# The masked products transposed by VectorE in 32x32 blocks and by DMAs through memory, in a gated block with experts

### Which function is being tuned?

```python
xn = _layernorm(x, axis=-1)

# gated branch, K_FACTOR = 0.5
s = silu(einsum('bsh,ih->bsi', xn, w_gate))
k = int(K_FACTOR * I)
_, idx = top_k(-abs(s), k)
s = s with the k entries of least magnitude of each row set to 0
s = s * einsum('bsh,ih->bsi', xn, w_up)
s = einsum('bsi,hi->bsh', s, w_down)

# 16 experts of inner width 128, two for each token by a grouped router,
# and one shared expert of inner width 256
y = sum over the chosen experts of gate * ((silu(xt @ w1 + b1) * (xt @ w2 + b2)) @ w3 + b3)
z = silu(xt @ sw1 + sb1) * (xt @ sw2 + sb2) @ sw3 + sb3
g = silu(y + z)
out = x + s * g
```

### Which lines change?

VectorE transposes each 32x32 block of the masked product in place. A tile then goes to a DRAM tensor, `turned`, by four DMAs (one for each group of 32 rows), which put block (q, c) at rows 32c and columns 32q. Two DMAs read it back with the columns of `s` on partitions, over the region of `s` that tiles 0 to 2 held, in two buffers. ScalarE and VectorE take high and low parts from there, no longer from PSUM. The eleven TensorE transposes of each tile are gone.

```diff
+        turned = nc.dram_tensor("turned", [NT * I, P], F32).ap()
...
+        turned_back = lambda t: s[:].rearrange("p t n -> p (t n)")[:, t % 2 * IC * P:(t % 2 + 1) * IC * P]
...
+            def store_turned(t):
+
+                sp.wait_ge(S["s_turned"], t + 1)
+                rows = turned[t * I:(t + 1) * I, :]
+                for q in range(0, P, BLOCK):
+                    sp.dma_start(rows[:, q:q + BLOCK].rearrange("(c a) b -> a c b", a=BLOCK),
+                                 s[q:q + BLOCK, t, :].rearrange("p (c b) -> p c b", b=BLOCK)
+                                 ).then_inc(turned_stored[t % 4], 16)
+
+            def load_turned(t):
+
+                for done in ((t, t + 1) if t < 2 else (t,)):
+                    sp.wait_ge(turned_stored[done % 4], 64 * (done // 4 + 1))
+                if t >= 2:
+                    sp.wait_ge(S["sdT_split"], 3 * (t - 1))
+                whole = (IC - 1) * P
+                sp.dma_start(turned_back(t)[:, 0:whole].rearrange("p (k m) -> p k m", m=P),
+                             turned[t * I:t * I + whole, :].rearrange("(k p) m -> p k m", p=P)
+                             ).then_inc(turned_loaded[t % 2], 16)
+                sp.dma_start(turned_back(t)[0:I_LAST, whole:], turned[t * I + whole:(t + 1) * I, :]
+                             ).then_inc(turned_loaded[t % 2], 16)
...
                 if j == 1:
                     load_down_part(2)
                     load_down_part(3)
+                if 11 <= j < 14:
+                    store_turned(j - 11)
+                elif j >= 14:
+                    load_turned(j - 14)
...
+            for t in range(3, 6):
+                store_turned(t)
+            load_turned(2)
             for t in range(NT):
                 if t == NT - 1:
                     break
                 sp.wait_ge(S["o_ready"], t + 1)
                 sp.dma_start(out[t * P:(t + 1) * P, :], o_sb[:, t % 2, :]).then_inc(out_stored[t % 2], 16)
+                if t < 2:
+                    store_turned(t + 6)
+                if t + 3 < NT:
+                    load_turned(t + 3)
...
             def product_high(t):
+                act.wait_ge(turned_loaded[t % 2], 32 * (t // 2 + 1))
+                if t >= 2:
+                    act.wait_ge(S["down_psum"], t - 1)
                 for q in range(3):
-                    n = min(4, IC - 4 * q)
-                    act.wait_ge(S["sdT_psum"], 3 * t + q + 1)
-                    if q == 0 and t >= 2:
-                        act.wait_ge(S["down_psum"], t - 1)
-                    nc.scalar.activation(sdT_high[:, t % 2, 4 * q * P:(4 * q + n) * P],
-                                         bank[q][:, 0:n * P], ACT.Copy).then_inc(S["sdT_high_ready"], 1)
+                    cols = slice(4 * q * P, min(4 * q + 4, IC) * P)
+                    nc.scalar.activation(sdT_high[:, t % 2, cols], turned_back(t)[:, cols], ACT.Copy
+                                         ).then_inc(S["sdT_high_ready"], 1)
...
+            def turn_blocks(t):
+
+                dve.wait_ge(S["s_masked"], t + 1)
+                dve.wait_ge(S["su_ready"], (t + 1) * NP_)
+                V.transpose(s[:, t, :], s[:, t, :]).then_inc(S["s_turned"], 1)
...
             for j in range(5 + HALF, FULL):
                 mul_h(j, j % 2)
                 for k in LOW_AFTER[j]:
                     low_down(k)
+                if j < 15:
+                    turn_blocks(j - 9)
...
-                    V.tensor_tensor(sdT_low[:, t % 2, cols], bank[q][:, 0:n * P],
+                    V.tensor_tensor(sdT_low[:, t % 2, cols], turned_back(t)[:, cols],
                                     sdT_high[:, t % 2, cols].bitcast(F32), ALU.subtract).then_inc(S["sdT_split"], 1)
...
                 mix_experts(t)
+                if t < 2:
+                    turn_blocks(6 + t)
                 if t < NT - 1:
                     finish(t)
...
-            def transpose_products(t):
-                pe.wait_ge(S["s_masked"], t + 1)
-                for q in range(3):
-                    if t >= 1:
-                        pe.wait_ge(S["sdT_split"], 3 * (t - 1) + q + 1)
-                    for k in range(4 * q, min(4 * q + 4, IC)):
-                        a, b = CHUNKS[k]
-                        ins = TE.transpose(bank[q][0:b - a, (k % 4) * P:(k % 4 + 1) * P], s[:, t, a:b], ident[:])
-                    ins.then_inc(S["sdT_psum"], 1)
-
-            pe.wait_ge(S["hT_ready"], n_extra * 2 + (FULL - 1))
-            transpose_products(0)
...
             for t in range(NT):
-                if t + 1 < NT:
-                    transpose_products(t + 1)
                 if t >= 1:
                     shared_third(t)
```

More of the change, by code:

```diff
@@ L66, in gated_block_kernel @@
     WARM = 14
+    BLOCK = 32
     WINDOW = 7
@@ L244, in gated_block_kernel @@
             h_psum sil_ready hT_ready y_psum y_ready y_stored0 y_stored1 all_y_stored y_zero y_zeroed
-            up_psum su_ready sdT_psum sdT_high_ready sdT_split down_psum z_psum yk_loaded0 yk_loaded1
+            up_psum su_ready s_turned turned_stored0 turned_stored1 turned_stored2 turned_stored3
+            turned_loaded0 turned_loaded1 sdT_high_ready sdT_split down_psum z_psum yk_loaded0 yk_loaded1
             x_again0 x_again1 mix_ready g_ready o_ready out_stored0 out_stored1 dve_step""".split()
@@ L253, in gated_block_kernel @@
         y_stored, x_again = pair_of("y_stored"), pair_of("x_again")
+        turned_stored, turned_loaded = [S[f"turned_stored{n}"] for n in range(4)], pair_of("turned_loaded")
         thr_ready, act_counted = pair_of("thr_ready"), pair_of("act_counted")
```

### Where does the old version spend its time?

One profiled execution on the slowest core, in us unless ns is written; L12 is line 12 of the kernel. 1 busy time (PEld: TensorE's weight loads), 2 busy tenths in 40 slices (PEclk: granted clock), 3 DMA queues, 4 the chain that ended last, 5 costly groups with the idle time before them and its releaser, 6 DMA issues.

```text
span 300.9 us, 4311 instructions
## 1 busy us (share of the span) xinstructions
PE 290.7 (97%) x1545; PEld 245.7 (82%) x1545; DVE 203.5 (68%) x445; ACT 139.6 (46%) x226; POOL 67.7 (22%) x72
## 2 busy tenths in 40 slices
PE   4899999999999999999999999899999999999995
PEld 4798888888788888888889888788788888888885
DVE  4974188899989998977776997733657523541532
ACT  1557464498496210676677455556813220211200
POOL 5509200077700202000020333200054122102000
PEclk9999999999999999999999999999999999999999
DMA  6929980000460114321012989932256424232101
GB/s 236 363 82 314 390 332 0 0 1 3 121 257 0 26 51 164 119 85 54 0 36 71 386 281 307 330 117 78 106 175 176 143 70 139 75 109 97 70 37 36
DMA packets 19851, 40.90 MB, mean 136 GB/s; under 512 B 2513, under 2 KB 4353, under 8 KB 19826
## 3 DMA queue, kind: packets, MB, share of 16 engines
q1 hardware_dynamic: 16690, 32.15, 30.6%
q0 software_dynamic: 3136, 8.43, 9.3%
HBM read 27.97 MB, written 12.61 MB: 135 GB/s over the span
## 4 chain that ended last, share of the span: by engine, by line
PE 76%; DVE 11%; ACT 9%; DMA 1%; issue 1%; DVEq 0%; SPq 0%; ACTq 0%
PE bank L1164 19%; PE bank L1166 19%; PE bank L1165 19%; PE bank L1276 8%; ACT act_junk L547 7%; PE bank L1285 5%; PE bank L1324 3%; PE bank L1248 2%; DVE s L990 2%; DMA s<-x 1%; DVE mag_rows L760 1%; DVE stats L743 1%; DVE xnT_low L734 1%; PE bank L1336 1%; ACT w_high L539 1%
## 5 line engine op out<-in xcount | busy, mean ns | idle before, releaser
L1164 PE MATMUL bank<-w_high,xnT_high 128*128 128x512 f32 (+2 forms) x192 | 71.8, 374 | 0.7 <-DVE xnT_low L734 0.7
L1166 PE MATMUL bank<-w_high,xnT_low 128*128 128x512 f32 (+2 forms) x192 | 71.5, 373 | 0.0
L1165 PE MATMUL bank<-w_low,xnT_high 128*128 128x512 f32 (+2 forms) x192 | 71.5, 372 | 0.0
L547 ACT ACTIVATE act_junk<-mag_rows,cur 128x1376 bf16<-128x1376 f32 x25 | 36.1, 1443 | 13.8 <-DVE cur L919 7.7
L1164 PEld LDWEIGHTS bank<-w_high,xnT_high 128*128 128x128 f32 x192 | 36.1, 188 | 6.7 <-DVE xnT_low L734 1.1
L1165 PEld LDWEIGHTS bank<-w_low,xnT_high 128*128 128x128 f32 x192 | 36.1, 188 | 5.6
L1166 PEld LDWEIGHTS bank<-w_high,xnT_low 128*128 128x128 f32 x192 | 36.1, 188 | 5.4
L1164 PE MATMUL bank<-w_high,sdT_high 128*128 128x512 f32 (+3 forms) x99 | 36.9, 373 | 0.0
L1166 PE MATMUL bank<-w_high,sdT_low 128*128 128x512 f32 (+3 forms) x99 | 36.7, 370 | 0.0
L1165 PE MATMUL bank<-w_low,sdT_high 128*128 128x512 f32 (+3 forms) x99 | 36.5, 369 | 0.0
L1126 DVE TENSOR_TENSOR y_sb<-mix_g,bank 128x512 f32<-128x512 f32 x7 | 4.8, 688 | 34.6 <-PE bank L1166 33.9
(11 more groups left out here) (210 smaller groups left out, 516.9 us busy)
## 6 DMA issues: line engine op xcount, KB each, us to landing
slot_y<-y_sb SPq DMA_DIRECT2D x1, 4096.0 KB, 17.5
slot_y<-y_sb SPq DMA_DIRECT2D x16, 256.0 KB, 3.8
s<-w_gate_t SPq DMA_DIRECT2D x2, 1024.0 KB, 12.4
xn_rows<-mag_rows SPq DMA_DIRECT2D x1, 2048.0 KB, 9.0
w_raw<-w_up_t SPq DMA_DIRECT2D x2, 1024.0 KB, 6.7
w<-expert_w SPq DMA_DIRECT2D x4, 512.0 KB, 4.0
w_more<-expert_w SPq DMA_DIRECT2D x4, 512.0 KB, 5.2
w_raw<-w_down_t SPq DMA_DIRECT2D x2, 1024.0 KB, 7.1
```

Of the source, the lines that this page charges most:

```text
L547: nc.scalar.activation(act_junk[:], mag[:, i, :], ACT.Sign, bias=cur[h][:, 0, i:i + 1], scale=-1.0, accum_out=signs[h][:, i:i + 1]).then_i ...
L1164: TE.matmul(dst, stat_high, mov_high, start=first, stop=False)
L1165: TE.matmul(dst, stat_high, mov_low, start=False, stop=False)
L1166: return TE.matmul(dst, stat_low, mov_high, start=False, stop=last)
```

### How long did it take before?

| | before |
|---|---|
| time, median of 3 | 301.63 us |
| profiled execution, its time and its span | 302.72 us, 300.9 us |
| TensorE matmuls busy | 290.7 us (97%) |
| VectorE busy | 203.5 us (68%) |
| ScalarE busy | 139.6 us (46%) |
| DMA traffic | 40.90 MB in 19851 packets, 136 GB/s |
| granted TensorE clock | 1.00 |
| chain that ended last | TensorE 76%, VectorE 11%, ScalarE 9%, DMA 1% |

### What was expected?

TensorE sets the closing stage's time, but the stores decide: 202 + 8 x 9.5 + 4 waits of 3 us puts tile 4 near 290; four tiles of 9.44 and 3 give 331, 332 as timed. Predicted 335 us, range 304 to 385.

### Faster or slower?

Slower: a run takes 5.4% more time than it did.

The changed kernel takes 319.39 us (median of 4 runs, 315.66 to 320.76) against 301.74 us before: ratio 1.054, 95% interval 1.0447 to 1.0633, slower by about 17.6 us. The ratio leaves out the execution of 320.76 us, which ran in the slower of two states. The profiled execution took 315.66 us with a span of 313.8 us, the quickest of the four; the others took 3.3 to 5.1 us longer, and no trace shows where.

The account below looks back on a forecast made before the run.

Parts of the forecast that it names:

- TensorE bounds the closing stage and the removal is worth 8 x 1.12 = 9 us: Closing stage: TensorE runs gapless at 10.56 us a tile; removing eight sets of transposes leaves 9.44 us a tile.
- VectorE's block transposes cost a microsecond or nothing: VectorE before the expert products: a pass of about 1.65 us fits idle stretches such as 2.13 us, delaying a us or less.
- Each load waits behind the stores, so the first tile starts late and TensorE idles: Shared queue: first load behind three stores, third behind six, tile 4 behind eight; tile 0 starts near 235 instead of 215.40 us.
- the sum for tile 0: Start of tile 0: first store near 202 us, plus 3 x 9.5 and 5, gives 235 us.
- A tile's store takes 9.5 us: Stores of 5504 pieces of 128 bytes: an estimate of 9.5 us a tile, the middle by ratio of two bounds.
- The upper bound: A tile's store at the mean price of a packet, 0.088 us on one of sixteen engines: 30 us.
- The term 8 x 9.5: Eight tiles' stores at 9.5 us each, ahead of tile 4's load, counted from 202 us.
- Beside the stores only the waits of 3 us and the tiles themselves count: After the eight stores: 4 waits and landings of 3 us, four tiles of 9.44 us and 3 us of ending.
- the sum of 331 us: End in the trace: tile 4 near 290 us, then four tiles of 9.44 us and 3 us of ending.
- The stated 335 us: The whole kernel's predicted time, range 304 to 385 us, with chance 0.85 of slower.
- If a tile's store takes about 3 us, the kernel ends at 296 us: Small pieces pipeline well: all loads but the first are in time, the first costs 2 to 4 us.
- the other side: Strongest way to a faster kernel: stores near the 3 us of their bytes, end at 296 us; chance of faster 0.12.

### Why was the prediction right in its direction and wrong in its size?

The main cause: the tiles' way through memory fills SyncE's queue, and the sixteen DMA engines behind it, just when TensorE needs its first tiles. Without the stores, and with loads of the same size from data that lie in memory from the start, the kernel takes 296.61 us, with the stores 319.39 us. When the same bytes went out in rows of 5504 bytes in place of 128-byte pieces it took 304.48 us, and with every store issued twice 364.93 us. So 22.8 us are the stores' cost, about 15 of them the price of small pieces. Against them stand about 10 us of removed transposes, of which the run without stores keeps 5.4 (301.98 - 296.61), since the first load is waited for (2.83 us) and TensorE starts slowly (2.8 us).

The steps of the prediction:

- **TensorE bounds the closing stage and the removal is worth 8 x 1.12 = 9 us.** It held, a little above its size: undisturbed tiles take 9.34 us instead of 10.56, so 8 x 1.22 = 9.8 us.
- **VectorE's block transposes cost a microsecond or nothing.** It held: 1.61 us each, and VectorE still waits 0.61 us before the expert product that follows.
- **Each load waits behind the stores, so the first tile starts late and TensorE idles.** It held. SyncE issues in program order; a load lands 5.6 us after its issue, against 4.7 us without the stores, so the late issue is what counts. With the measured store time the sum for tile 0 is 202 + 3 x 5.6 + 5 = 224 us, and the trace has 223.73, but that close a match is luck: the first store went out at 198.30 us and not 202, and from the end of the third tile's stores (214.90 us) to TensorE's start it took 8.8 us and not 5. That the end moves by eight times a tile's store held too where TensorE already waits: with every store doubled the end moved 45.5 us against 8 x 5.6 = 44.8. It does not hold for leaving the stores out, which moves it by 22.8 us only, as TensorE then sets the time.
- **A tile's store takes 9.5 us.** This is the step that failed. It was the middle by ratio between 3.0 us by bytes (2.9 with the tile's 688 KB in the unit of the 4096 KB) and 30 us by the mean price of a packet. It measured 5.6 us in the queue and 4.6 us of all sixteen engines. The upper bound was no price of a small piece: the packets of the kernel before carry 1.93 KB on average and take 88 ns each. The eight tiles' stores took 149.4 - 112.5 = 36.9 us of all sixteen engines, so each of the 128-byte pieces took 36.9 x 16 / (8 x 5504) = 0.0134 us of one. The term 8 x 9.5 was too large by 8 x 3.9 = 31 us.
- **Beside the stores only the waits of 3 us and the tiles themselves count.** This was incomplete. Corrected for the store alone, the sum of 331 us falls to 300, below the 313.8 us of the trace; two things made up for it. The second batch of stores doesn't follow the first at once: issues end near 215 us and begin again at 229.13 us, after two loads and the last expert outputs have gone through the same queue and landed. And after the idle stretches ahead of tile 0 and tile 2 TensorE runs at a granted clock of 0.5, with matmuls 0.43 us apart instead of 0.23: some eight of them each time, about 3 us. The stated 335 us also lies 3 us above the prediction's own sum of 332, without a reason given.
- **If a tile's store takes about 3 us, the kernel ends at 296 us.** This was the other side, and it was too low: with the stores in rows of 5504 bytes three tiles went out in 9.93 us, 3.3 us for each, and the kernel still took 304.48 us, with TensorE waiting 4.24 us at tile 0 and 2.36 us at tile 2.

The trace's difference of 313.8 - 300.9 = 12.9 us adds up from its rows but for about 1 us: 9.8 us removed, 17.9 us of idle stretches, about 3 us of slow down products, 2 us of two slow pairs of expert matmuls (2.07 us instead of 1.02), and 1.7 us by which this execution reached the same pair of expert matmuls earlier (201.31 against 202.99 us). In the expert stage 4.7 of the 17.9 us, 3.81 and 0.89, end with a signal of SyncE: it was held by the stores and was late to tell that the next slot's weights were the ones already there. The prediction had expert weights queue behind the stores, and none were loaded in that time. In the wait of 3.81 us the expert product was late too, ready 0.3 us before TensorE went on, as ScalarE had waited 5.50 us for an earlier expert output to land behind the stores.

Two ideas about order brought no gain that the runs can show. Putting the load of tile 2 ahead of the stores gave 318.50 us: the wait of 8.4 us at tile 2 became 8.9 us at tile 3. Putting ScalarE's last two copies of expert outputs ahead of tile 0's high part gave 316.84 us, within the scatter of the changed kernel, and the second batch began about 1 us earlier, counted from the first store. With the engines' share at 0.99 to 1.05 from 229 to 265 us, the two orders only chose who waits.

Left open: whether a second queue for the stores would spare TensorE part of those 4.7 us, and how much of the rest it would move. It wasn't tried, and so full engines and a full single queue are told apart only by the engines' share: 0.99 to 1.05 from 229 to 265 us, but 0.83 from 198 to 215 us, where the first batch goes out.

### What carries over to other kernels?

A detour through memory has to be priced in time of all DMA engines, store and load together: here 4.6 + 2.6 = 7.2 us for each tile, against the 1.12 us of TensorE that it replaced. It pays only where that time is free before the consumer needs the data, and a test for it is cheap: leave the stores out, then issue them twice; if doubling moves the end by what the stores take, the queue is full, and reordering has little to gain. The two orders tried here gained nothing that shows. An engine that issues transfers and also passes signals is late with both when its queue is full. When a DMA is cut into small pieces, neither bytes over bandwidth (3.0 us here) nor the mean price of large packets (30 us) gives its time (5.6 us); measure one with that piece.

### What did the runs show of the hardware beyond what was expected?

- Pieces of 128 bytes are cheaper than feared: 0.0134 us of one engine each, twice the time of the same bytes in rows of 5504 bytes (4.6 against 2.3 us of sixteen engines for the 688 KB of a tile).
- Issuing isn't free when much stands in the queue: twelve stores held SyncE 16.66 us, a single one up to 2.43 us, where the quickest of the same shape took 0.34 us. All that follows in its program waits, signals too: two waits of TensorE, 3.81 and 0.89 us, ended only with such a signal.
- After an idle stretch of 2.83 us TensorE came back at a granted clock of 0.50, for about 6 us, or fourteen matmuls, in the run without stores.
